# Values of a windowed attention projected once per token, with the odd windows filled by transfers inside SBUF

### What does this kernel compute?

```python
DIM, DEPTH, HEADS, DIM_HEAD, WINDOW = 128, 6, 16, 64, 32
INNER, QK_SCALE = HEADS * DIM_HEAD, 8.0

def local_attention(q, k, v):            # b, h, n, d
    ...
    bq, bk, bv = (t.reshape(b, h, nw, w, d) for t in (q, k, v))
    def look(t):                         # each window sees itself and the window before
        p = jnp.pad(t, ((0, 0), (0, 0), (1, 0), (0, 0), (0, 0)))
        return jnp.concatenate([p[:, :, :nw], p[:, :, 1:]], axis=3)
    bk2, bv2 = (look(bk), look(bv))
    ...
    sim = jnp.where(mask, -jnp.finfo(sim.dtype).max, jnp.einsum('bhwie,bhwje->bhwij', bq, bk2) * QK_SCALE)
    return jnp.einsum('bhwij,bhwje->bhwie', jax.nn.softmax(sim, -1), bv2).reshape(b, h, n, d)

def attn_layer(x, Wqkv, qs, ksc, Wo):
    q, k, v = ...                        # x @ Wqkv, split into heads
    q, k = l2norm(q) * qs, l2norm(k) * ksc
    q = q * cos * scale + rotate_half(q) * sin * scale
    k = k * cos * inv + rotate_half(k) * sin * inv
    return merge_heads(local_attention(q, k, v)) @ Wo

for i in range(DEPTH):
    x = attn_layer(shift_tokens(x), Wqkv[i], q_scale[i], k_scale[i], Wo[i]) + x
    x = ffn_layer(shift_tokens(x), ln_g[i], ln_b[i], W1[i], b1[i], W2[i], b2[i]) + x
```

### Which lines change?

Values are projected in tiles of 128 tokens, each token once: 8 products of values a layer in the first three layers and 6 in the last three, in place of 14, 14, 12, 12, 10 and 10. The copies from PSUM fill the even windows of `m.v` only. ScalarE and VectorE share the copies of the first four products, ScalarE makes both halves of the rest. The odd windows are filled by transfers inside SBUF (12 a layer, 8 in the last), which swap the halves of the even windows beside them; SyncE issues them behind the last rotation of the projection. In the attention, TensorE waits for the transfers of a group of windows ahead of the tile that reads them.

```diff
--- before.py
+++ after.py
@@ -572,7 +572,7 @@
 
 
 
-    STEPS = ("scores", "read", "shifted", "exp", "turned", "pt", "pv", "ov", "back", "o", "dve", "out", "stored")
+    STEPS = ("moved_0", "moved_1", "moved_2", "scores", "read", "shifted", "exp", "turned", "pt", "pv", "ov", "back", "o", "dve", "out", "stored")
 
     def __init__(self, k, ctx, name, win, rows, sems):
         self.name, self.win, self.halo, self.width = name, win, 64 - win, sum(rows)
@@ -581,7 +581,9 @@
         width = self.width
         self.q = k.sb(ctx, name + "_q", [P, PAIRS, width])
         self.k = k.sb(ctx, name + "_k", [P, PAIRS, self.halo + width])
-        self.v = k.sb(ctx, name + "_v", [P, self.nw + self.nw % 2, PAIRS * DH])
+        self.v = k.sb(ctx, name + "_v", [P, self.nw + (self.nw + 1) % 2, PAIRS * DH])
+        self.moves = [b for b in ((1, 3), (5, 7), (9, 11, 13)) if b[0] < self.nw]
+        self.moves = [tuple(w for w in b if w < self.nw) for b in self.moves]
         self.S = sems
 
     def open(self, k, ctx):
@@ -624,6 +626,7 @@
         at, rows = self.tiles[i]
         W = self.win
         pe.wait_ge(self.S["pt"], i + 1)
+        self.wait_moved(pe, i)
         if i:
             pe.wait_ge(self.S["o"], i)
         for pair in range(PAIRS):
@@ -633,6 +636,14 @@
                     ins = pe.matmul(k.bank[W * j:W * j + W, bank + p, DH * pair:DH * pair + DH],
                                     self.pt[r, i % 2, pair, W * j:W * j + W], self.v[r, at // W + j, DH * pair:DH * pair + DH], start=True, stop=True)
         ins.then_inc(self.S["pv"], 1)
+
+    def wait_moved(self, pe, i):
+
+        at, rows = self.tiles[i]
+        before = at // self.win
+        for n, windows in enumerate(self.moves):
+            if before <= windows[0] < (at + rows) // self.win or (n + 1 == len(self.moves) and i + 1 == len(self.tiles)) or i == 0 and n == 0:
+                pe.wait_ge(self.S[f"moved_{n}"], 64)
 
     def back(self, k, pe, i, bank):
 
@@ -2387,7 +2398,7 @@
     x = k.xn[:, 0:SPAN]
     S = {n: k.sem(k.ctx, "l3f_" + n) for n in (
         "zeros", "moved", "wloaded", "shift", "raw", "rotated_0", "rotated_1", "rotated_2", "qk", "sq", "n2", "nt", "ntt", "zero", "inv", "iturned", "it", "spread",
-        "cos", "sin", "sum", "kdone", "vmm", "vc", "vd", "vlate", "added", "nothing", "own", "g")}
+        "cos", "sin", "sum", "kdone", "vmm", "vc", "vd", "added", "nothing", "own", "g")}
     R = {n: k.sem(k.ctx, "l3g_" + n) for n in ("w", "wo", "zeros", "shift", "gate", "a", "gelu", "h", "mm", "x", "final", "combined", "stored")}
     ln = [k.sem(k.ctx, "l3g_ln_" + n) for n in NORM_STEPS]
     A = {n: k.sem(k.ctx, "l3f_" + n + "_attended") for n in Local.STEPS}
@@ -2443,36 +2454,33 @@
             ik = k.sb(scratch, f"l3f_ik_{first}", [P, kwidth])
 
 
-            starts = [(i, i + 2) for i in range(m.nw) if i % 4 < 2 and i + 2 < m.nw]
-            rest_of = [i for i in range(m.nw) if all(i not in p for p in starts)]
-            starts += [tuple((rest_of + [None])[:2])] if rest_of else []
-            PRODUCTS = 2 * len(starts)
-            EARLY = 9
-            LATE = {i: EARLY + n for n, i in enumerate((10, 12, 13, 14, 15)[:PRODUCTS - EARLY])}
-
-            def window_values(pe, e, psum):
-
-                low, high = starts[e // 2]
-                if high == low + 2:
-                    at = first + WIN * low
-                    return pe.matmul(psum, sh[:, at:at + P], wv[:, e % 2, :], start=True, stop=True)
-                for n, i in enumerate((low, high)):
-                    if i is not None:
-                        at = first + WIN * i
-                        ins = pe.matmul(psum[64 * n:64 * n + 64, :], sh[:, at:at + 64], wv[:, e % 2, :], start=True, stop=True)
-                return ins
-
-            def value_halves(e):
-
-                r = slice(64 * (e % 2), 64 * (e % 2) + 64)
-                return [None if i is None else m.v[r, i, :] for i in starts[e // 2]]
-
-            def uppers(n):
-
-                return sum(value_halves(e)[1] is not None for e in range(n))
+            VALUE_TILES = -(-kwidth // P)
+            PRODUCTS = 2 * VALUE_TILES
+            VALUE_AT = {i: e for e, i in enumerate((0, 1, 2, 3, 5, 7, 10, 12)[:PRODUCTS])}
+            SHARED_COPIES = 4
+
+            def value_rows(e):
+
+                return min(P, kwidth - P * (e // 2))
+
+            def project_values(pe, e, psum):
+
+                size = value_rows(e)
+                at = first + P * (e // 2)
+                return pe.matmul(psum[0:size, :], sh[:, at:at + size], wv[:, e % 2, :], start=True, stop=True)
+
+            def value_low(e):
+                size = min(64, value_rows(e))
+                return m.v[64 * (e % 2):64 * (e % 2) + size, 4 * (e // 2), :], slice(0, size)
+
+            def value_high(e):
+                size = value_rows(e) - 64
+                return m.v[64 * (e % 2):64 * (e % 2) + size, 4 * (e // 2) + 2, :], slice(64, 64 + size)
 
             LAG = 4
-            VALUE_BANKS = (4, 7)
+
+            def value_bank(e):
+                return 7 if e < 6 and e % 2 else 4
             def masks(i):
 
                 at, size = m.tiles[i]
@@ -2513,16 +2521,15 @@
                         if i == 11:
                             act.wait_ge(S["iturned"], 1)
                             act.copy(ik[:, :], k.bank[:, 4, 0:kwidth]).then_inc(S["it"], 1)
-                        if i < EARLY:
-                            act.wait_ge(S["vmm"], i + 1)
-                            act.copy(value_halves(i)[0], k.bank[0:64, VALUE_BANKS[i % 2], :]).then_inc(S["vc"], 1)
-                        if i in LATE:
-                            act.wait_ge(S["vmm"], LATE[i] + 1)
-                            low, high = value_halves(LATE[i])
-                            ins = act.copy(low, k.bank[0:64, 4, :])
-                            if high is not None:
-                                ins = act.copy(high, k.bank[64:P, 4, :])
-                            ins.then_inc(S["vlate"], 1)
+                        if i in VALUE_AT:
+                            e = VALUE_AT[i]
+                            act.wait_ge(S["vmm"], e + 1)
+                            to, of = value_low(e)
+                            ins = act.copy(to, k.bank[of, value_bank(e), :])
+                            if e >= SHARED_COPIES and value_rows(e) > 64:
+                                to, of = value_high(e)
+                                ins = act.copy(to, k.bank[of, value_bank(e), :])
+                            ins.then_inc(S["vc"], 1)
                     act.wait_ge(S["n2"], 4)
                     act.wait_ge(S["ntt"], 1)
                     act.activation(nt[:, 0:width], k.bank[:, 5, 0:width], ACT.Sqrt).then_inc(S["nt"], 1)
@@ -2553,32 +2560,23 @@
                         if i in (4, 8, 12):
                             norms(i // 4 - 1)
                         if i == 9:
-                            pe.wait_ge(S["vc"], EARLY - 1)
-                            pe.wait_ge(S["vd"], uppers(EARLY - 1))
+                            pe.wait_ge(S["vc"], 6)
                             turn_norms(1, 7, [(KB * j, KB) for j in range(NB)])
                         if i == 11:
-                            pe.wait_ge(S["vc"], EARLY)
-                            pe.wait_ge(S["vd"], uppers(EARLY))
                             pe.wait_ge(S["inv"], 1)
-                            if LATE:
-                                pe.wait_ge(S["vlate"], 1)
+                            if PRODUCTS > 6:
+                                pe.wait_ge(S["vc"], 7)
                             for j in range(NB):
                                 ins = pe.transpose(k.bank[:, 4, KB * j:KB * j + KB], kn[0:KB, j, :, :].rearrange("p a b -> p (a b)"), k.ident[0:KB, 0:KB])
                             ins.then_inc(S["iturned"], 1)
-                        if i < EARLY:
-                            if i >= 2:
-                                pe.wait_ge(S["vc"], i - 1)
-                                pe.wait_ge(S["vd"], uppers(i - 1))
-                            window_values(pe, i, k.bank[:, VALUE_BANKS[i % 2], :]).then_inc(S["vmm"], 1)
                         if i >= 12:
                             pe.wait_ge(S["it"], 1)
-                        if i in LATE:
-                            if i == 10:
-                                pe.wait_ge(S["vc"], EARLY)
-                                pe.wait_ge(S["vd"], uppers(EARLY))
-                            else:
-                                pe.wait_ge(S["vlate"], LATE[i] - EARLY)
-                            window_values(pe, LATE[i], k.bank[:, 4, :]).then_inc(S["vmm"], 1)
+                        if i in VALUE_AT:
+                            e = VALUE_AT[i]
+                            if 2 <= e < 6:
+                                pe.wait_ge(S["vc"], e - 1)
+                                pe.wait_ge(S["vd"], e - 1)
+                            project_values(pe, e, k.bank[:, value_bank(e), :]).then_inc(S["vmm"], 1)
```

(24 more changed lines are left out.)

### What did one profiled run look like?

One profiled execution on the slowest core, in us unless ns is written; L12 is line 12 of the kernel. 1 busy time (PEld: TensorE's weight loads), 2 busy tenths in 40 slices (PEclk: granted clock), 3 DMA queues, 4 the chain that ended last, 5 costly groups with the idle time before them and its releaser, 6 DMA issues. The chain is left out here.

```text
span 1522.4 us, 30344 instructions; the slowest of 8 cores (1489.0 to 1522.4 us)
## 1 busy us (share of the span) xinstructions
PE 1336.0 (88%) x12106; PEld 810.1 (53%) x12106; DVE 958.6 (63%) x1454; ACT 776.6 (51%) x1418; POOL 198.3 (13%) x199
## 2 busy tenths in 40 slices
PE   7999989956899999999998787797888888878887
PEld 3445459944465556556554334535536546446455
DVE  4835356634566656666665577487587677786784
ACT  3524346431566566556654363372565555644644
POOL 0000401230000000000000132040140230220300
PEclk9997999986999999999999787897999999999998
DMA  8002105412000000000003032041140140220300
GB/s 241 24 1 54 41 28 176 142 42 55 18 20 6 15 20 13 8 20 15 1 1 136 0 91 68 15 108 45 37 129 3 44 116 2 69 83 16 73 10 5
DMA packets 44684, 75.79 MB, mean 50 GB/s; under 512 B 9136, under 2 KB 30400, under 8 KB 43264
## 3 DMA queue, kind: packets, MB, share of 16 engines
q1 hardware_dynamic: 42320, 65.82, 15.5%
q0 software_dynamic: 2224, 8.03, 1.7%
HBM read 45.52 MB, written 5.24 MB: 33 GB/s over the span
## 5 line engine op out<-in xcount | busy, mean ns | idle before, releaser
L1790 ACT ACTIVATE l2a_p<-banks,l2a_top 128x1024 f32<-128x1024 f32 x128 | 142.8, 1115 | 132.6 <-DVE l2a_top L1735 132.6
L1735 DVE TENSOR_REDUCE l2a_top<-banks 128x1 f32<-128x1024 f32 x128 | 150.9, 1220 | 35.4 <-PE banks L1662 35.4
L1744 DVE COPY l2a_pt<-banks 128x512 f32<-128x512 f32 x128 | 88.6, 692 | 113.0 <-PE banks L1672 106.1
L1672 PE MATMUL banks<-ident,l2a_p 128*128 128x128 f32 x1024 | 138.1, 278 | 8.5 <-ACT l2a_pt L1781 4.2
L1672 PEld LDWEIGHTS banks<-ident,l2a_p 128*128 128x128 f32 x1024 | 110.7, 141 | 59.9 <-ACT l2a_p L1790 36.0
L1662 PE MATMUL banks<-l2a_k,l2a_q 64*128 64x512 f32 x512 | 128.9, 622 | 2.0 <-PEq L1594 2.0
L1686 PE MATMUL banks<-l2a_pt,l2a_v 128*64 128x256 f32 x1024 | 124.4, 385 | 0.0
L1686 PEld LDWEIGHTS banks<-l2a_pt,l2a_v 128*64 128x64 f32 x1024 | 68.0, 136 | 75.0 <-issue 47.2
L2552 PE MATMUL banks<-l3f_sh,l3f_wq 128*128 128x448 f32 (+6 forms) x192 | 82.1, 510 | 10.7 <-PEq L2720 8.1
L1781 ACT COPY l2a_pt<-banks 128x512 f32<-128x512 f32 x128 | 74.3, 580 | 15.4 <-PE banks L1672 15.4
L1827 POOL COPY l2a_wide<-l2a_sum 128x256 f32<-128x256 f32 x32 | 20.2, 630 | 450.4 <-DVE l2a_sum L1748 450.4
(11 more groups left out here) (407 smaller groups left out, 2626.6 us busy)
## 6 DMA issues: line engine op xcount, KB each, us to landing
moe_ew<-in_moe_experts SPq DMA_DIRECT2D x16, 386.0 KB, 4.7
l3f_wq<-in_l3f_wqk SPq DMA_DIRECT2D x6, 1024.0 KB, 5.0
l2a_q<-l2a_q SPq DMA_DIRECT2D x32, 128.0 KB, 2.3
l3f_rot<-l3f_straight SPq DMA_DIRECT2D x32, 112.0 KB, 2.3
l3f_rot<-l3f_straight SPq DMA_DIRECT2D x32, 104.0 KB, 2.2
l3f_wv<-in_l3f_wv SPq DMA_DIRECT2D x6, 512.0 KB, 5.6
l3f_wo<-in_l3f_wo SPq DMA_DIRECT2D x6, 512.0 KB, 4.0
l3f_rot<-l3f_straight SPq DMA_DIRECT2D x32, 96.0 KB, 2.2
```

Of the source, the lines that this page charges most:

```text
L1672: ins = pe.transpose(k.bank[:, 4 + half, P * c:P * c + P], p[:, u % 2, at:at + P], k.ident[:, :])
L1735: dve.tensor_reduce(top[:, u % 4:u % 4 + 1], two(2 * (u % 2)), AX.X, ALU.max, negate=True).then_inc(S["top"], 1)
L1744: dve.tensor_copy(pt[:, m % 2, h, 4:8, at:at + P], k.bank[:, 5, :].rearrange("p (a b) -> p a b", b=P)).then_inc(S["kept_b"], 1)
L1790: act.activation(p[:, u % 2, :], two(2 * (u % 2)), ACT.Exp, bias=top[:, u % 4:u % 4 + 1], accum_out=total[:, m % 2, i:i + 1]).then_inc(S[" ...
```

### What were the times without the change?

| | |
|---|---|
| time, median of 3 | 1528.6 us |
| the profiled execution | 1524.2 us; span of its slowest core (core 3) 1522.4 us |
| spans of the 8 cores | 1489.0 to 1522.4 us |
| busy, share of the span | TensorE 88%, VectorE 63%, ScalarE 51%, GpSimd 13% |
| projections of the six layers begin at about | 884, 988, 1090, 1198, 1306, 1415 us |
| TensorE, a full product of values (2 passes of 128x512 fp32) | 124 passes (62 products), and 28 passes for those of 64 rows |
| ScalarE, copies to `m.v` of 64x512 fp32 | 54 + 18 + 13, median 577 to 581 ns |
| VectorE, copies to `m.v` of 64x512 fp32 | 53, median 694 ns |
| transfers of a rotation, each of 72 to 120 KB | 32 a layer, median 2.1 to 2.3 us to landing |
| granted TensorE clock of core 3 | 0.935 over the span, 1.00 in nearly all of the projections |

### What was predicted before the run?

VectorE was taken to limit the middle of the projections, each ending in a barrier. Gains of 22.8 us less 7 us for SyncE, about 15 us, cut to 14 us for the clock, gave 1514.5 us, range 1503 to 1527 us.

### Faster or slower?

New time over old: 1.0062, so slower.

The changed kernel takes 1531.6 us (median of 11 runs), the kernel before 1524.2 us (median of 11 in the same comparison): a ratio of 1.0062, 95% interval 1.0038 to 1.0087. It is slower by about 9 us, where 14 us less was forecast. In some executions of every kernel the cores of one die show a lower clock and take some per cent longer; the ratios here are of the executions without that, so that 0.62% of the time before makes 9 us where the two medians differ by 7.

A forecast was written before the change was run, and what follows sets the result against it.

The forecast's parts named there:

- The gain that was to outweigh this: In the six projections, savings summed layer by layer, 4.0 + 4.0 + 3.2 + 4.2 + 3.7 + 3.7 = 22.8 us, before SyncE's cost.
- SyncE's issues were to cost 7 us: Before the projections' barrier: twelve issues take 7.4 us against 6.0 us left, so it comes 1.4 us later in five layers.
- In the middle of a projection the limit was to be VectorE: Steps 4 to 8: five copies, about 3.4 us, leave VectorE; 2.7 us a layer gained, about 1 us more in three.
- this load: In the middle of a projection: ScalarE gains less, as it now makes both halves of two or more products.
- The late steps, without products between the spreads, were to give 3.6 us: Late projection steps: 1.3 us gained in each of the first two layers, 0.5 us in the third and fourth.
- The prediction had allowed 1 us for it: Whole kernel: some gain may be lost to the clock after longer idle times, so 14 us instead of about 15.
- The landings of the transfers were not to matter: Start of the attentions: landings cost nothing, as the first weighing comes some 8 us behind the barrier.
- The prediction's sum: Over six layers: 22.8 us gained, less 7 us for SyncE, given as about 15 us.

### Why was the prediction wrong?

The main cause of the slower time is the end of the six projections, where SyncE issues the new transfers ahead of a barrier of all engines: from the last rotation's issue to VectorE's first instruction behind the barrier the six layers took 36.3 us before and 52.9 us with the change, 16.6 us more. Two runs show that it is these issues. With the same transfers issued behind the barrier, and no other work altered, the kernel took 1515.5 us, 0.65% less than the kernel before; with the transfers added to the kernel before, which keeps all its products and copies, it took 1541.6 us, 1.1% more. The gain that was to outweigh this, 22.8 us, came to 4.5 us: from the start of the projections to step 15 the six layers took 185.3 us before and 180.8 us after.

- *SyncE's issues were to cost 7 us: 12 x 0.62 us against 6.0 us of slack, 1.4 us in five layers.* The mechanism was right, and this term was sized too small; it measured 16.6 us. An issue does take 0.63 us from one to the next. But in each of the first five layers of the slowest core one of the twelve was longer (1.4 to 1.8 us), and on the mean of the cores they ended 8.5 to 9.1 us behind the rotation in place of 7.4 us; the slack was 5.7 us on average over the six barriers and not the third layer's 6.0; and it was taken as if the barrier came at once when SyncE is done, where VectorE starts 0.6 us later (9.7 us against 9.1 us in the first layer). SyncE's wait at six barriers went from 34.0 us to 1.0 us: all of the slack was used up, and 3 us a layer came on top. In the sixth layer, with eight transfers, 0.7 us were lost where none was expected. Where a slack of 6 us is set against issues of 7.4 us, a small error of either is a large one of the difference. The Trainium skill, in "Perfetto Trace Analysis", section "DMA Instruction — HWDGE (DVE, Sync)", says that the profile's span of such an issue is the sequencer's part, the making of the descriptors included, and that the movement of the data isn't in it. By that page, the trace agrees: nearly all spans are 0.56 to 0.60 us, the landings come 2.4 us after the issue, and it is the spans that held up the barrier.

- *In the middle of a projection the limit was to be VectorE, so that five copies less on it bring the inverted norms forward, 2.7 us a layer up to the spreads, 19 us in all with 1 us more in three layers.* This is the step that failed, and the largest miss. From step 4 to the turned norms the six layers took 87.8 us before and 84.2 us after, 3.6 us less, and 1.2 us came ahead of that. VectorE wasn't the limit where the copies went. In the steps 4 to 8 of the kernel before, TensorE worked without a break in every layer (6.80 of 6.80 us in the fifth), while VectorE stood idle for 0.5 to 0.8 us and ScalarE for 0.9 to 1.4 us (means of the cores). From step 8 to the turning of the norms, 2.6 to 2.9 us, nothing changed in five of the layers. The lag was read off the first layer, where VectorE's cosine of step 10, which stands ahead of the inversion, began 1.9 us after ScalarE had made its input. These lines are ScalarE's copy, VectorE's sine ahead of the cosine and the cosine, of the kernel before in the first layer, and then copy and cosine in the fifth, where the lag was 0.6 us:

```profile
905.13 0.53 ACT L2506 COPY l3f_straight<-banks 128x448 f32<-128x448 f32 x1 [0.21 <-PE banks L2552]
905.96 1.65 DVE L2631 TENSOR_TENSOR l3f_part<-l3f_rot,l3f_scaled 128x480 f32<-128x480 f32 x1
907.54 0.61 DVE L2642 TENSOR_TENSOR l3f_q<-l3f_straight,l3f_scaled 128x448 f32<-128x448 f32 x1
...
1330.73 0.43 ACT L2506 COPY l3f_straight<-banks 128x320 f32<-128x320 f32 x1 [0.21 <-PE banks L2552]
1331.76 0.48 DVE L2642 TENSOR_TENSOR l3f_q<-l3f_straight,l3f_scaled 128x320 f32<-128x320 f32 x1
```

  What stands ahead of the first cosine is a sine of 1.65 us, made long by an add of GpSimd, and not a copy. So what VectorE got back shows up in its sines: 29 copies, 20 us, went, and the 96 sines took 20 us more. A sine that began while GpSimd was adding ended 0.45 us (median) after the add; in the changed kernel more of them did, and earlier in the add, and they took 1.35 us in the median, others 0.52 us. The Trainium skill, "GPSIMD Engine Reference", section "Specifications", says that GpSimd's SBUF interface is shared with VectorE and contended by VectorE's instructions with two SBUF inputs. By that row, the trace agrees: the sine reads two tensors in SBUF and waits, the copy of values from PSUM doesn't; 232 of 424 of these began during an add in the kernel before and took 0.69 us like the others. But this wait isn't what holds the steps 4 to 8. With GpSimd's adds cut to 8 columns, so that most of the rotation is left out of the sum, the sines were down at 0.55 us and the steps 4 to 8 still took 39.1 us. Behind step 8 the adds do cost: the turned norms came 4.2 us sooner after it in the six layers, 3.1 us of that in the first.

- With fewer products on TensorE, what holds the steps 4 to 8 of the changed kernel in the main is ScalarE, which got the upper halves of the products as well. In the fifth layer it waits once for TensorE there, 0.7 us, and from then on works without a break up to step 8; its timeline shows 2.1 us for a step with a product:

```profile
1325.96 0.58 ACT L2528 COPY l3f_v<-banks 64x512 f32<-64x512 f32 x1
1326.55 0.58 ACT L2531 COPY l3f_v<-banks 32x512 f32<-32x512 f32 x1
1327.15 0.45 ACT L2514 COPY l3f_straight<-banks 128x352 f32<-128x352 f32 x1
```

  In the sixth layer the two products of these steps have 64 rows and need no second copy: there the four steps went from 6.5 us to 5.3 us, in the fifth only from 6.7 to 6.3 us. No run takes these copies off ScalarE alone, so this is read from the trace. The prediction named this load in passing and gave it no price.

- *The late steps, without products between the spreads, were to give 3.6 us.* The mechanism was right, and the low clock took it back. At the full clock the stretch from the turned norms to step 15 was 8.5 in place of 9.1 us in the third layer and 7.2 in place of 8.7 us in the fourth (medians of the cores). But the clock was low for 20.3 us of the steps 8 to 15, against 1.1 us before, and where it was low the fourth layer's stretch took 11.7 us and the fifth's 10.9 us; the sum came out at 52.0 us against 51.7 us. With the transfers behind the barrier and 17 unread products put into TensorE's waits of steps 9 and 11, the low clock went from 23.7 to 0.6 us, and the steps 8 to 15 from 98.1 to 91.8 us; the late ones among them then took 47.8 us, 3.9 us less than before. So the clock was worth about 6 us, somewhat more than the change gains in these steps without it (96.8 to 91.8 us). The prediction had allowed 1 us for it.

- *The landings of the transfers were not to matter.* That holds: the attentions took 290.9 us with the change and 293.8 us before, and 290.3 us with all transfers issued 7 us later still. Why they are a little shorter wasn't looked into.

The prediction's sum has a slip that changes little: 22.8 us less 7 us is 15.8 us and not 15.

Together: 16.6 us at the barriers and 1.5 us more from step 15 to the last rotation, less 1.2, 3.6 and 0 us in the steps 0 to 11, plus 0.3 us in the late ones, make the projections 13.7 us longer (253.7 against 240.0 us, one execution each); 2.9 us came back in the attentions. The timed difference is 9 us. What makes one of twelve issues longer stays open.

### What carries over to other kernels?

An engine that is idle at a barrier has a budget, not free time: add up the issues that are put there, the odd long one too, and compare the sum with that engine's own wait at the barrier, and if they are close, issue behind the barrier, where the same transfers cost nothing here. No engine is the limit of a loop before the trace shows, in every layer and not only in the first, that something waits for it; a longer instruction may only be waiting itself. And work taken from TensorE can take its clock along: look at how busy it stays in the stretch that is left, and price the low clock there.

### What did the hardware show beyond that?

A multiply of VectorE with two inputs in SBUF that began during an add of GpSimd ended 0.45 us after the add (median, in both kernels). In the changed kernel 351 of the 768 sines on 8 cores began so and took 1.35 us in the median, others 0.52 us; in the kernel before it was 279, which began later in the add and took 0.81 us. With the adds cut to 8 columns the sines of the slowest core took 0.55 us in the median.

TensorE's clock went from 2.4 to 1.2 GHz inside a stretch of 6.7 us in which TensorE was busy for 3.43 us, with no wait longer than 2.3 us, and then stayed there through 13.3 us in which TensorE counted as busy throughout. In the same stretch of the kernel before, TensorE was busy for 5.89 of 7.1 us and the clock stayed at 2.4 GHz. Nearly all issues of SyncE for a transfer inside SBUF of 128 KB took 0.56 to 0.60 us, but in every burst of twelve on the slowest core one took 1.4 to 1.8 us.
